# A two-layer attention and mixture kernel: one accumulator bank for two head groups in the second attention, and causal masks written over their diagonal halves alone

### Which function is being tuned?

```python
x = x + attn_a(layernorm(x), w_qkv, w_out, head_scales)   # 8 heads of 16, causal
x = x + ffn(layernorm(x), Wr, br, W1, b1, W2, b2, gamma, beta)
x = x + attn_b(layernorm(x), Wq, Wk, Wv)                  # 16 heads of 8, not causal
x = x + ffn(layernorm(x), ...)

# attention: softmax(q k^T * scale [+ geometric term]) v, per head
# ffn: 8 experts (128 -> 512 -> 128, relu), the best two per token,
#      weighted by a softmax over the two logits, added to its input, layer norm
```

### Which lines change?

The masks of wide banks write only the half of each head that holds the diagonal block, as two pieces of 128 columns out of the narrow mask's table; the tables for wide masks go, with their memsets and casts. The other half of each head is first written by its product, which overwrites, since the flags of the bank were cleared by the mask's start.

In the second attention two groups share the same 256 columns of a bank: the heads of the second of them have their values and ones in columns 16 to 24 of their block of 32, with zeros in 0 to 15, and their products are added to those of the first. One bank of 256 columns then holds eight heads, at a spacing of 16. So `results` copies 256 columns instead of 512, `tokens_back` does two transposes a call instead of four, and `normed` reads blocks of 16. The order of the heads in the weights is changed on the host to keep the order of the output, `values` copies to two places, and `pool_fill` sets the ones in two pieces for the second attention.

```diff
@@ results
-                    n = G // 2
-                    act.wait_ge("av_done", g0 + b[st] * G + (half + 1) * n)
-                    nc.scalar.copy(oT[:, sl[st], half * n:half * n + n, :],
-                                   pO[half][:, 0:n * T].rearrange("p (a t) -> p a t", a=n)).then_inc(s_("o_sb"), 1)
+                    act.wait_ge("av_done", g0 + b[st] * G + (half + 1) * (G // 2))
+                    nc.scalar.copy(oT[:, sl[st], half, :], pO[half][:, 0:T]).then_inc(s_("o_sb"), 1)
@@ values
+                        if li:
+                            to = vaug[:, sl[4], :, :, :].rearrange("p c h w -> p (c h w)")
+                            to = bass.AP(tensor=to.tensor, offset=to.offset,
+                                         ap=[to.ap[0], [16 * 32, QC], [8 * 32 + 16, 2], [32, 8], [1, hd]])
+                            src = misc(li, "v", T).rearrange("p (c k h d) -> p c k h d", c=QC, k=2, d=hd)
@@ exp_bank
-                        mask(dst[:, :], maske_w[:, :, :, :].rearrange("p a b q -> p (a b q)"))
+                        mask(dst[:, :].rearrange("p (a w) -> p a w", a=2)[:, :, 0:P], maske_n[:, 0:2, :])
@@ max_bank
-                        mask(dst[:, :], maskm_w[:, :, :, :].rearrange("p a b q -> p (a b q)"))
+                        mask(dst[:, :].rearrange("p (a w) -> p a w", a=2)[:, :, P:T], maskm_n[:, 0:2, :])
@@ weigh
-                    bank, lo = (g, 0) if G == 2 else (g // 2, g % 2 * T)
+                    bank, half = (g, 0) if G == 2 else (g // 2, g % 2)
+                    slot = 4 * g if G == 2 else half * 8 + bank * 4
...
-                        mm = nc.tensor.matmul(pO[bank][32 * j:32 * j + 32, at:lo + T],
-                                              vaug[:, sl[st], kc, 4 * g + j, :], rhs,
-                                              start=(kc == 0), stop=(kc == QC - 1), skip_group_check=True)
+                        mm = nc.tensor.matmul(pO[bank][32 * j:32 * j + 32, at:T], vaug[:, sl[st], kc, slot + j, :], rhs,
+                                              start=(kc == 0 and half == 0), stop=(kc == QC - 1 and half == G // 2 - 1),
+                                              skip_group_check=True)
@@ tokens_back
-                            for g in range(G):
+                            for g in range(2):
@@ normed
-                    src = misc(li, "oT2" if i else "oT", 2 * T).rearrange("p (n w) -> p n w", w=32)
+                    src = misc(li, "oT2" if i else "oT", T if li else 2 * T).rearrange("p (n w) -> p n w", w=2 * hd if li else 32)
@@ pool_fill
+            if n:
+                nc.gpsimd.memset(vaug[:, :, :, 0:8, L["hd"]:L["hd"] + 1], 1.0)
+                nc.gpsimd.memset(vaug[:, :, :, 8:16, 16 + L["hd"]:17 + L["hd"]], 1.0).then_inc(s_("ones_set"), 1)
@@ start of VectorE
-            for mk in (maskm_w, maske_w):
-                nc.vector.memset(mk[:, :, :, :], 0.0).then_inc(s_("bf_made"), 1)
-            dve.wait_ge("bf_made", 2)
...
-            for a in range(2):
-                nc.vector.tensor_copy(maskm_w[:, a, 1, :], cst[:, 1, :])
-                nc.vector.tensor_copy(maske_w[:, a, 0, :], cst[:, 2, :])
```

More of the change, by code:

```diff
@@ L163, in build @@
         minusb = sb("minusb", [P, P], BF16)
-        maskm_w = sb("maskm_w", [P, 2, 2, P], BF16)
         maskm_n = sb("maskm_n", [P, 4, P], BF16)
-        maske_w = sb("maske_w", [P, 2, 2, P], BF16)
         maske_n = sb("maske_n", [P, 4, P], BF16)
@@ L195, in build @@
         prob = sb("prob", [P, 2, 4, 512])
-        oT = sb("oT", [P, RING, 4, T])
+        oT = sb("oT", [P, RING, 2, T])
         rden = sb("rden", [P, QC, 16])
@@ L264, in s_ @@
             return sems[name]
-        for name in """consts_in x_in proj_in weights_in bf_made consts_made filled wq_ps wq_made ones_set spare_in
+        for name in """consts_in x_in proj_in weights_in consts_made filled wq_ps wq_made ones_set spare_in
             c_sum c_add c_stats1 c_stats c_eps c_rstd c_bias c_norm c_gam c_bet c_x
@@ L455, in values @@
                         act.wait_ge("v_ps", V[4])
-                        nc.scalar.copy(vaug[:, sl[4], :, 0:H, 0:hd],
-                                       misc(li, "v", T).rearrange("p (c h d) -> p c h d", c=QC, d=hd))\
-                            .then_inc(s_("v_sb"), 1)
+                        if li:
[3 more added lines that the diff above has]
+                            src = misc(li, "v", T).rearrange("p (c k h d) -> p c k h d", c=QC, k=2, d=hd)
+                        else:
+                            to = vaug[:, sl[4], :, 0:H, 0:hd]
+                            src = misc(li, "v", T).rearrange("p (c h d) -> p c h d", c=QC, d=hd)
+                        nc.scalar.copy(to, src).then_inc(s_("v_sb"), 1)
                 def ln_columns():
@@ L682, in weigh @@
                             pe.wait_ge("v_sb", V[st])
-                        if lo == 0:
+                        if half == 0:
                             pe.wait_ge("o_sb", o0 + (b[st] - 1) * 2 + bank + 1)
                     for j in range(4):
-                        at, src = lo, prob[:, g % 2]
+                        at, src = 0, prob[:, g % 2]
                         if not L["causal"]:
@@ L691, in weigh @@
                         else:
-                            rhs, at = src[:, 2, j * P:(j + 1) * P], lo + P
-                        mm = nc.tensor.matmul(pO[bank][32 * j:32 * j + 32, at:lo + T],
-                                              vaug[:, sl[st], kc, 4 * g + j, :], rhs,
-                                              start=(kc == 0), stop=(kc == QC - 1), skip_group_check=True)
+                            rhs, at = src[:, 2, j * P:(j + 1) * P], P
+                        mm = nc.tensor.matmul(pO[bank][32 * j:32 * j + 32, at:T], vaug[:, sl[st], kc, slot + j, :], rhs,
+                                              start=(kc == 0 and half == 0), stop=(kc == QC - 1 and half == G // 2 - 1),
+                                              skip_group_check=True)
                     if kc == QC - 1:
@@ L1409, in pool_fill @@
             pool.wait_ge("filled", n + 2)
-            nc.gpsimd.memset(vaug[:, :, :, :, L["hd"]:L["hd"] + 1], 1.0).then_inc(s_("ones_set"), 1)
+            if n:
+                nc.gpsimd.memset(vaug[:, :, :, 0:8, L["hd"]:L["hd"] + 1], 1.0)
+                nc.gpsimd.memset(vaug[:, :, :, 8:16, 16 + L["hd"]:17 + L["hd"]], 1.0).then_inc(s_("ones_set"), 1)
+            else:
+                nc.gpsimd.memset(vaug[:, :, :, :, L["hd"]:L["hd"] + 1], 1.0).then_inc(s_("ones_set"), 1)
         @block.sync
@@ L1605, with by_row @@
     D = P
-    def by_row(w, H):
-        return w.reshape(D, H, D // H).transpose(0, 2, 1).reshape(D, D)
+    def by_row(w, H, order=slice(None)):
+        return w.reshape(D, H, D // H)[:, order].transpose(0, 2, 1).reshape(D, D)
     HA, HB = LAYERS[0]["H"], LAYERS[1]["H"]
+    halves = _np.arange(HB).reshape(2, 4, 2)
+    order, v_order = halves.transpose(0, 2, 1).reshape(-1), halves.transpose(2, 0, 1).reshape(-1)
     wqkv = a["L0_attn_a_w_qkv"]
@@ L1643 @@
         "wq_t": by_row(wqkv[:, 0:D], HA).T,
-        "w_b": _np.concatenate([by_row(a["L0_attn_b_Wq"].T, HB), by_row(a["L0_attn_b_Wk"].T, HB),
-                                a["L0_attn_b_Wv"].T], axis=1),
+        "w_b": _np.concatenate([by_row(a["L0_attn_b_Wq"].T, HB, order), by_row(a["L0_attn_b_Wk"].T, HB, order),
+                                a["L0_attn_b_Wv"].T.reshape(D, HB, D // HB)[:, v_order].reshape(D, D)], axis=1),
         "hs_in": _np.tile(a["L0_attn_a_head_scales"], D // HA).reshape(D, 1),
```

### What does the profiler show before the change?

The page is one execution under the profiler, slowest core; times in us unless marked ns, Lnnn a source line. Parts: engine busy times, 40 slices in busy tenths (PEclk is TensorE's granted clock), DMA queues, the critical chain, the costliest instruction groups (busy, mean ns, idle before and its releaser), DMA issues.

```text
span 1006.2 us, 22168 instructions
## 1 busy us (share of the span) xinstructions
PE 813.6 (81%) x6318; PEld 574.9 (57%) x6318; DVE 647.6 (64%) x2334; ACT 481.9 (48%) x1129; POOL 434.8 (43%) x510
## 2 busy tenths in 40 slices
PE   2799999986189999915998999899998359999930
PEld 1355555554179999902554555555554149999920
DVE  3346767665346666645788778887884526666657
ACT  2456666654023333312676566657775213333323
POOL 4002444435735555521335444545232515666643
PEclk9999999999589999955899799989997669999975
DMA  6545554431277888616343444334320167777754
GB/s 181 126 95 118 128 127 126 126 83 44 76 218 229 229 231 234 183 42 169 109 120 93 118 122 120 90 103 124 104 76 23 42 190 228 232 232 230 228 158 129
DMA packets 111618, 141.89 MB, mean 141 GB/s; under 512 B 14896, under 2 KB 90544, under 8 KB 108976
## 3 DMA queue, kind: packets, MB, share of 16 engines
q1 hardware_dynamic: 102208, 121.10, 44.0%
q0 software_dynamic: 9088, 18.89, 5.7%
q10 hardware_dynamic: 256, 1.08, 0.4%
HBM read 102.88 MB, written 36.66 MB: 139 GB/s over the span
## 4 chain that ended last, share of the span: by engine, by line
PE 56%; DVE 16%; issue 11%; DMA 7%; ACT 4%; POOL 3%; SPq 3%; DVEq 0%; POOLq 0%; ACTq 0%
PE attn L1307 14%; PE score L1298 7%; PE max L1298 7%; DVE mx L905 5%; PE max L660 5%; PE attn L693 5%; PE score L636 3%; PE misc L729 3%; PE misc L701 2%; POOL xs L1165 2%; DMA qst<-scr 2%; PE attn L1289 2%; PE misc L759 2%; PE max L608 2%; PE score L608 1%
## 5 line engine op out<-in xcount | busy, mean ns | idle before, releaser
L905 DVE TENSOR_REDUCE mx<-max 128x2 f32<-128x512 f32 x352 | 238.3, 683 | 97.4 <-PE max L660 94.2
L430 ACT ACTIVATE prob<-score 128x512 f32<-128x512 f32 x352 | 204.9, 602 | 125.1 <-PE score L636 122.0
L1390 POOL DMA_INDIRECT ys<-yt,idw x156 | 150.2, 963 | 149.1 <-DVE yt L1361 123.7
L339 POOL TENSOR_TENSOR rstd<-rstd,halfm 128x2 f32<-128x2 f32 (+1 forms) x65 | 51.3, 789 | 312.5 <-DVE rstd L332 312.3
L660 PE MATMUL max<-kst,qst 72*128 72x256 bf16 (+2 forms) x768 | 144.4, 279 | 24.3 <-DVE mx L905 16.8
L1307 PE MATMUL attn<-wsl,prob 128*128 128x128 f32 x1248 | 152.1, 275 | 0.0
L1165 POOL DMA_INDIRECT xs<-row,index x128 | 126.5, 989 | 47.3 <-issue 28.6
L1307 PEld LDWEIGHTS attn<-wsl,prob 128*128 128x128 f32 x1248 | 145.7, 192 | 0.1
L636 PE MATMUL score<-qst,kst 74*128 74x256 bf16 (+2 forms) x768 | 141.3, 274 | 3.0 <-DMA qst<-mparts 2.7
L1326 ACT ACTIVATE prob<-score,wsl 128x256 f32<-128x256 f32 x78 | 37.0, 474 | 218.7 <-PE score L1298 218.7
L693 PE MATMUL attn<-prob,vaug 128*32 128x256 f32 (+1 forms) x1536 | 119.5, 384 | 1.3 <-ACT prob L430 0.6
(11 more groups left out here) (142 smaller groups left out, 1235.9 us busy)
## 6 DMA issues: line engine op xcount, KB each, us to landing
wsl<-in_wall SPq DMA_DIRECT2D x78, 578.0 KB, 4.2
scr<-parts SPq DMA_DIRECT2D x32, 384.0 KB, 2.9
qst<-scr SPq DMA_DIRECT2D x64, 192.0 KB
xt<-xs SPq DMA_DIRECT2D x78, 132.0 KB
kst<-scr SPq DMA_DIRECT2D x16, 576.0 KB
row<-row SPq DMA_DIRECT2D x32, 128.0 KB, 3.5
yg<-ys SPq DMA_DIRECT2D x32, 128.0 KB, 2.8
kst<-scr SPq DMA_DIRECT2D x16, 192.0 KB
```

The lines of the kernel that those rows point to most:

```text
L339: nc.gpsimd.tensor_tensor(rstd[:, which, slot, :, 1], rstd[:, which, slot, :, 0], half, ALU.pow)\
L430: nc.scalar.activation(prob[:, g % 2, k, :], pS[(g * NB + k) % 2][:, :], ACT.Exp)\
L905: nc.vector.tensor_reduce(mx[:, sl[4], a:a + 2 * n - 1:2], pM[(g * NB + k) % 2][:, :].rearrange("p (h w) -> p h w", h=n), axis=AX.X, op=AL ...
L1390: nc.gpsimd.indirect_dma_start(out=ys, out_offset=bass.IndirectOffsetOnAxis(ap=idw[:, k, c, 0:1].bitcast(U32), axis=0), in_=yt[:, k, c, :] ...
```

### How long did it take before?

| | |
|---|---|
| median of three runs | 1011.74 us (1009.86 to 1013.29) |
| profiled execution | 1008.01 us |
| its span | 1006.2 us |
| TensorE busy | 813.6 us (81%) |
| VectorE busy | 647.6 us (64%) |
| ScalarE busy | 481.9 us (48%) |
| GpSimd busy | 434.8 us (43%) |
| mean granted TensorE clock | 0.897 of full speed |

### Did it help?

New time over old: 0.9896, so faster.

The changed kernel takes 998.4 us (median of 9 runs, 997.32 to 1005.72) beside 1010.98 for the kernel before on the same chip (9 runs, 1006.0 to 1015.59). The ratio is 0.9896, with an interval from 0.9864 to 0.9928: 10.5 us less, where 9.0 were forecast. (The medians lie 12.6 us apart, which the interval still holds. Gains given with a ratio go by the ratio, the others are differences of medians.) The profiled execution is one of the longer ones, 1004.66 us with a span of 1002.8 us and a mean granted clock of 0.887 (before: 0.897). So the kernel got shorter while TensorE's clock got lower, and what follows is mostly about that.

What follows compares the result with a forecast made beforehand. TensorE was taken to pace the first attention, the order within the step the second. Start 0.5, masks 7.3 and accumulator 1.2 summed to 9.0 us, forecasting 1002.7 us; 8-in-10 range 996 to 1011.

Steps and rivals of the forecast that it cites:

- The start: Start of the first attention: four of VectorE's 12 mask-table casts go, 0.54 us, on the path with certainty.
- The masks: First attention: wide masks of 256 columns instead of 512 save 7.3 us over filling, full steps and draining, bounds 5.3 to 9.6.
- the full step: First attention: each full step gains 0.33 to 0.52 us, taken as 0.42, so 4.2 over ten steps.
- ScalarE, full from there on, is late next: First attention's full steps: ScalarE's path limits five of the eight masks to at most about 0.19 us of their 0.55.
- The filling: First attention up to 81.5 us: 18 wide masks there, shortened, give 2.2 us.
- The shared accumulator: Second attention: fewer transposes and narrower copies of results give 1.2 us, bounds 0 and 1.8.
- lie in cover: Second attention's full steps: saved transposes (7 us of TensorE) and copies (7.4 us of ScalarE) show no time, beside busy VectorE.
- the draining: End of the second attention: two sets of transposes between score banks, each shorter by 2 x 0.22, give 0.9 us.
- Rival 2: Second attention: longer lower-clock stretches, four 20.40 us steps become 21.84, +5.8 us, giving 1008.5; chance 0.11.
- Rival 1: First attention not paced by TensorE: only start and filling gain, about 2 us, giving 1009.7; chance 0.09.
- Rival 3: Second attention: all full steps fall to the long form of 21.84 us, +15.1, giving 1017.8; chance 0.06.
- rival 4: Second attention: lower-clock stretches vanish, steps take 19.45 us, 8.3 us more gain, giving 994.4; chance 0.08.

Runs made afterwards that it cites:

- fourth run: Changed kernel plus six unread products of 512 columns in TensorE's wait in each full step of the second attention: 986.22 us, ratio 0.9775.
- fifth: Kernel before the change plus the six unread products in the second attention's waits: 998.43 us, ratio 0.9916.
- seventh run: Kernel before the change plus the shared accumulator and the six unread products, masks of 512 columns kept: 993.77 us, ratio 0.9867.

### Why the prediction came out, point by point

The number was right (1002.7 forecast; 998.4 and 1001.26 measured), but that is in part luck: the masks gave less than their term and the accumulator more, and the clock, which had no term in the sum, took back about what was missing from it.

- **The start, 0.54 us, "on the path with certainty".** Right in size: 0.53 us between the other profiles with eight and with twelve casts. It isn't certain in each execution. VectorE is held up behind GpSimd's fill until 8.7 us in all of them, and in the first profile after, the hold fell on an earlier operation, `geo`, which took the gain back.
- **The masks, 7.3 us: mis-sized.** With the clock held they gave 5.6 together with the start (7.8 in the sum), without the products 3.9. The term that was surely off is the full step: 0.30 us and not 0.42 (mean 12.55 instead of 12.85; the common one 12.46, with 12.35 forecast), so 3 us and not 4.2 over ten steps. (The long step of 13.32 us, which the prediction has as every third one, comes once in the nine full steps before.) The cause is the one named, "ScalarE, full from there on, is late next": taking the copy out of ScalarE's path gave 0.23 more a step. The filling gave 1.05 us in the first profile and 2.1 in the fourth run's; 2.2 were forecast. Over all profiles with the copy in its place it took 56.3 us in the mean with wide masks (four, 54.0 to 57.5) and 53.9 without (eight, 51.7 to 55.4): 2.35 less, with a spread that is larger. The remaining 1 us to 5.6 isn't located; it is less than the intervals. That 256 columns in two pieces cost half of 512 held (0.12 against 0.23 us).
- **The shared accumulator, 1.2 us: mis-sized, about 5 with the clock held and 0 without.** The step that failed is that the transposes "lie in cover". In full steps it is nearly so (0.12 us of 0.44). It isn't so in the draining, which was counted with 0.9 us and shows 3.3 as the mean of the profiles, 1.7 at equal clock. There TensorE runs for long at half speed. That fewer transposes also shorten the time at the lower clock there isn't shown: it was 43 us in the mean with eight (40.9 to 44.4) and 40.5 with four, but with four it varies from 30.7 to 51.2. Steps (1.6 us over eleven) and draining together make 3.3 to 4.9 us, where the runs have 4.7 and 5.9. The copies' share (1.7) isn't resolved.
- **The clock, given no term, only rivals.** Rival 2 came true in part: not four steps more in the long form, but one, and two that had been at 1.00 are at 0.91 and 0.92; 41.0 us at the lower clock instead of 30.7, and in the run's sums 10 to 14 us more. Between runs of one kernel without the products, a us more at the lower clock goes with 0.24 to 0.36 us more time, so this costs 2.4 to 5.0 us. The profiles say the same of the full steps alone: the eleven ahead of the draining take 217.9 us with the accumulator (mean of three) and 217.0 without (two), where it makes them 1.6 us shorter with the clock held, so the clock takes 2.5. That the lower clock hangs on the long wait is shown by the fourth and fifth runs: with it filled, no full step has any. That the accumulator brings more of it by a longer wait, as rival 2 had it, isn't shown. The long wait kept its 1.5 us, and with the new one of 0.34 us alone, in the fourth run, the clock stays at 1.00. What speaks for the accumulator is that the three profiles with it (and no products) have 34.1 to 41.0 us in these steps, and the two without it 30.7 each. The Trainium skill, "TensorE: Matmul & The Clock Gate", section "HAM oscillation — how this bites in real kernels", describes a loop in which a wait for data in every round brings the lower clock back in every round. The trace agrees for most steps, and with waits of 1.5 us, shorter than those in the page's example.
- **The sum.** With the clock held: 12.2 us measured (5.6 for masks and start, 4.7 for the accumulator, 1.9 that neither has alone). Less 2.4 to 5.0 for the clock it is 7 to 10; the two comparisons gave 10.5 and 6.9 by their ratios, with intervals of about 3 us to either side. The forecast of 9.0 lies between.
- **Rival 1** would have common steps of 12.7 us; they are at 12.46 to 12.52, nearer to the 12.35 of the forecast. **Rival 3** (all steps in the long form) and **rival 4** (no stretches) did not come; what rival 4 would be worth, the extra products show: 8.3 us were estimated, and the kernel before gained 7.8 by them (1006.23 to 998.43).

Open: the masks alone also raise the time at the lower clock (214.7 us against 204.6). Their one profile has the surplus in the draining of the first attention, where TensorE now has less to do, but two profiles with wide masks (the fifth and seventh run's) have such stretches there too, so the cause isn't shown. Why the accumulator brings more time at the lower clock into the second attention's full steps is open as well. Whether the two halves together give more than their sum (12.2 against 10.3 with products) isn't resolved; the difference is smaller than the intervals. In the profiles of the fifth and seventh run the way from the last full step of the first attention to its first expert tile took 87.4 and 84.6 us, in the kernel before 80.9, without a cause found.

### What carries over to other kernels?

Work taken off an engine "in cover" is not free of effect when the engine is TensorE: the time at the lower clock can grow by as much as was saved, so look at the granted clock of a step before pricing a saving there, and measure the saving again with the clock held by products that nobody reads. Read filling and draining by themselves: transposes that are nearly covered in the middle were worth 2 to 3 us at the end. Look at where a wait falls, not only at the sum: the long wait stayed as it was, and most of the saved time became a new one elsewhere. And when an intended saving shows no time (the accumulator alone: 0.9999), the cause may be an equal cost elsewhere and not that the saving is absent.

### What did the runs show that was not expected?

- Six useless products of 512 columns per step, at 0.22 us each, made the kernel 12 to 15 us shorter: a full step went from 20.25 us at a granted clock of 0.92 to 18.98 at 1.00. They also narrowed the runs: 984.02 to 989.47 us against 994.75 to 1006.63 for the same kernel without them, measured beside it.
- The same draining took 92.99 us at 0.86 and 98.14 at 0.79 in two executions of one program.
- At the start one VectorE operation per execution lasts until GpSimd's fill ends at 8.7 us. In 13 profiles it is the cast `identb` (2.3 us), in one the product `geo` (2.78 us, 0.78 in another execution of the same program), and that made the start 0.6 us longer.
- 0.44 us of transposes taken from a step left the long wait at 1.5 us and made a new one of 0.34 us.
